# A bias of the experts moved from VectorE to TensorE, with wider rows, other dummy products and an earlier table trip

## What was changed

Rows in DRAM grow by one element, from 71 and 135 to 72 and 136 floats (288 and 544 bytes). b2 is no longer broadcast to a tile of its own: it is loaded into partition 96 of the columns of the first weights (only partitions 0 to 64 of those are used by the first products), and each second product is followed by a product of one row (ones times b2) that accumulates into the same output. VectorE's b2 additions and their two tables go. The dummy products between the phases are changed in number and in what they wait for, with new ones between the two expert phases. ScalarE's table trip is ahead of most of its pads, and pads move from GpSimd to SyncE and ScalarE.

```diff
-ONE, STD, MEAN, GAP, DEST, E1, RANK1, ACC = C, C + 1, C + 2, C + 3, C + 4, C + 5, C + 6, C + 7
-ROW0 = C + 7
+ONE, STD, MEAN, GAP, DEST, E1, RANK1, ACC = C, C + 1, C + 2, C + 3, C + 4, C + 5, C + 6, C + 8
+ROW0 = C + 8
-REGION = 112
+REGION = 110
+B2 = 96
-        b2s = sb("b2s", [P, E * C])
+        onesf = sb("onesf", [P, HALF])
-        PADS_SP, PADS_ACT = 26, 46
+        PADS_SP, PADS_ACT = 28, 56
...
-            sp.dma_start(b2s[:], b2_row.to_broadcast([P, E * C])).then_inc(weights_in, 16)
             sp.wait_ge(img_ok, PAIRS * PARTS)
             sp.dma_start(wall[:], experts).then_inc(weights_in, 16)
+            sp.wait_ge(weights_in, 16)
+            sp.dma_start(wall[B2:B2 + 1, :].rearrange("p (e c) -> p e c", c=WCOLS)[:, :, 0:C],
+                         b2_row.rearrange("o (e c) -> o e c", c=C)).then_inc(weights_in, 16)
...
             pe.wait_ge(s_pos, POS * GROUPS)
-            keep_busy(12)
-            pe.wait_ge(s_tbl, PADS)
+            keep_busy(18)
+            pe.wait_ge(tbl_in_row, 16)
+            for p in range(HOMES):
+                pe.wait_ge(s_sent[p], GROUPS // HOMES * TILES * 16)
             keep_busy(6)
-            pe.wait_ge(s_tbl, TBL)
-            keep_busy(6)
-            pe.wait_ge(tbl_in_row, 16)
-            keep_busy(2)
+            pe.wait_ge(filled, 16 * (PADS_ACT + 1))
+            pe.wait_ge(filled_pool, 16 * (EXT - PADS_ACT))
+            keep_busy(8)
...
-                        m = pe.matmul(bank[half, k // 2 * C:(k // 2 + 1) * C],
+                        pe.matmul(bank[half, k // 2 * C:(k // 2 + 1) * C],
                                       hid[r % 2][:, k * HALF:(k + 1) * HALF],
-                                      wst[r % 4][:, k, HID:WCOLS], start=True, stop=True)
+                                      wst[r % 4][:, k, HID:WCOLS], start=True, stop=False, skip_group_check=True)
+                        m = pe.matmul(bank[half, k // 2 * C:(k // 2 + 1) * C], onesf[B2:B2 + 1, :],
+                                      wst[r % 4][B2:B2 + 1, k, 0:C], start=False, stop=True, skip_group_check=True)
...
             units(pe, (0, turn_unit(a_in, UH * 16, a_turn, a_xT)), (1, hidden_a), (2, outs_a))
+            keep_busy(8)
+            pe.wait_ge(a_y, UNITS)
+            keep_busy(4)
+            for r in range(RING):
+                pe.wait_ge(a_sent[r], LAPS * UB * 16)
+            keep_busy(4)
             units(pe, (0, turn_unit(b_in, 16, b_turn, b_xT)), (1, hidden_b), (2, outs_b))
...
+            v.memset(crow[:], 0.0).then_inc(zeroed, 1)
+            v.memset(onesf[:], 1.0).then_inc(zeroed, 1)
+            for p in range(HOMES):
+                v.memset(rows[p][:], 0.0).then_inc(zeroed, 1)
...
-            def add_b2(n, r, table, weight, done):
-                v.load(owners, tbl_row[0:1, table, bass.ds(unit(n, r) * UH, UH)])
-                for k in range(UH):
-                    e = v.snap(owners[k], min_val=0, max_val=(E - 1) * C)
-                    half = slice(k % 2 * HALF, (k % 2 + 1) * HALF)
-                    acc = xin[r][half, k // 2, ACC:ROW1]
-                    m = v.scalar_tensor_tensor(acc, b2s[half, bass.ds(e, C)], weight(k // 2)[half], acc,
-                                               ALU.mult, ALU.add)
-                m.then_inc(done, 1)
...
-            units(v, (0, stage_unit(0, a_ymm, a_wv)), (0, route_unit), (0, gates_unit), (1, b2_unit_a), (2, y_unit_a))
+            units(v, (0, stage_unit(0, a_ymm, a_wv)), (0, route_unit), (0, gates_unit), (2, y_unit_a))
...
-            units(v, (0, stage_unit(3, b_ymm, b_wv)), (0, dest_unit), (0, b2_unit_b), (2, y_unit_b))
+            units(v, (0, stage_unit(2, b_ymm, b_wv)), (0, dest_unit), (2, y_unit_b))
...
             act.wait_ge(s_tbl, TBL)
-            act.dma_start(tbl_dram[0:3].rearrange("a p k -> p a k"), tbl_i[:, 0:3, :]).then_inc(tbl_out, 16)
-            pad_extents(act, PADS_SP + 8, PADS_ACT, filled)
+            act.dma_start(tbl_dram[0:2].rearrange("a p k -> p a k"), tbl_i[:, 0:2, :]).then_inc(tbl_out, 16)
+            pad_extents(act, PADS_SP + 8, PADS_SP + 12, filled)
             act.wait_ge(tbl_out, 16)
-            act.dma_start(tbl_row[:, 0:3], tbl_dram[0:3].rearrange("a p k -> a (p k)").unsqueeze(0)
+            act.dma_start(tbl_row[:, 0:2], tbl_dram[0:2].rearrange("a p k -> a (p k)").unsqueeze(0)
                           ).then_inc(tbl_in_row, 16)
+            pad_extents(act, PADS_SP + 12, PADS_ACT, filled)
```

More of the change, by code:

```diff
@@ L146, in tower @@
         slots1 = nc.dram_tensor("second_rows", [SLOTS1, ROW1], F32, kind="Internal").ap()
-        tbl_dram = nc.dram_tensor("half_table", [5, P, TK], I32, kind="Internal").ap()
+        tbl_dram = nc.dram_tensor("half_table", [3, P, TK], I32, kind="Internal").ap()
         out_rows = out.rearrange("b n c -> (b n) c")
@@ L218, in tower @@
         tbl_f = sb("tbl_f", [P, 3, TK])
-        tbl_i = sb("tbl_i", [P, 5, TK], I32)
-        tbl_row = sb("tbl_row", [1, 5, P * TK], I32)
+        tbl_i = sb("tbl_i", [P, 3, TK], I32)
+        tbl_row = sb("tbl_row", [1, 3, P * TK], I32)
         pad_row = sb("pad_row", [1, EXT], I32)
@@ L333, in tower @@
         a_ymm = sem("a_ymm")
-        a_b2 = sem("a_b2")
         a_y = sem("a_y")
@@ L345, in tower @@
         b_ymm = sem("b_ymm")
-        b_b2 = sem("b_b2")
         b_y = sem("b_y")
@@ L351, in tower @@
         PADS = 10 + SPARES
-        TBL = PADS + 18
+        TBL = PADS + 17
         SETUP_V = 5 + TAPS - EARLY
@@ L480, in _ @@
                 load_a(0, r)
-            sp.wait_ge(s_dense, 10)
-            sp.dma_start(tbl_dram[3:5].rearrange("a p k -> p a k"), tbl_i[:, 3:5, :]).then_inc(tbl1_out, 16)
+            sp.wait_ge(s_dense, 9)
+            sp.dma_start(tbl_dram[2:3].rearrange("a p k -> p a k"), tbl_i[:, 2:3, :]).then_inc(tbl1_out, 16)
             sp.wait_ge(tbl1_out, 16)
-            sp.dma_start(tbl_row[:, 3:5], tbl_dram[3:5].rearrange("a p k -> a (p k)").unsqueeze(0)
+            sp.dma_start(tbl_row[:, 2:3], tbl_dram[2:3].rearrange("a p k -> a (p k)").unsqueeze(0)
                          ).then_inc(tbl1_in_row, 16)
@@ L788, in _ @@
             v.memset(zero[:], 0.0).then_inc(zeroed, 1)
+            v.memset(crow[:], 0.0).then_inc(zeroed, 1)
+            v.memset(onesf[:], 1.0).then_inc(zeroed, 1)
+            for p in range(HOMES):
+                v.memset(rows[p][:], 0.0).then_inc(zeroed, 1)
+            v.wait_ge(zeroed, 16)
             v.memset(crow[:, ONE:ONE + 1], 1.0).then_inc(zeroed, 1)
@@ L1124, in move_on @@
                 m(7)
-            v.wait_ge(zeroed, 15)
+            v.wait_ge(zeroed, 21)
             v.wait_ge(img_ok, PARTS)
@@ L1172, in _ @@
             v.tensor_scalar(tbl_i[:, 0, :], tbl_f[:, 0, :], float(WCOLS), None, ALU.mult).then_inc(s_tbl, 1)
-            v.tensor_scalar(tbl_i[:, 2, :], tbl_f[:, 0, :], float(C), None, ALU.mult).then_inc(s_tbl, 1)
             b(PADS + 15)
@@ L1196, in _ @@
             d(8)
-            v.tensor_scalar(tbl_i[:, 3, :], tbl_f[:, 2, :], float(E - 1), float(WCOLS), ALU.min, ALU.mult
-                            ).then_inc(s_dense, 1)
-            v.tensor_scalar(tbl_i[:, 4, :], tbl_f[:, 2, :], float(E - 1), float(C), ALU.min, ALU.mult
+            v.tensor_scalar(tbl_i[:, 2, :], tbl_f[:, 2, :], float(E - 1), float(WCOLS), ALU.min, ALU.mult
                             ).then_inc(s_dense, 1)
@@ L1260, in add_y, with y_unit_a @@
                 m.then_inc(done, 1)
-            def b2_unit_a(n, r):
+            def y_unit_a(n, r):
                 u = unit(n, r)
@@ L1279, in dest_unit @@
                 v.tensor_copy(ydst[r][:].unsqueeze(2), xin[r][:, :, DEST:DEST + 1]).then_inc(b_dst, 1)
-            def b2_unit_b(n, r):
-                add_b2(n, r, 4, lambda k: xin[r][:, k, GAP:GAP + 1], b_b2)
             def y_unit_b(n, r):
                 u = unit(n, r)
-                v.wait_ge(b_b2, u + 1)
                 v.wait_ge(b_ymm, u + 1)
                 add_y(n, r, lambda k: xin[r][:, k, GAP:GAP + 1], b_ymm, b_y)
-            units(v, (0, stage_unit(3, b_ymm, b_wv)), (0, dest_unit), (0, b2_unit_b), (2, y_unit_b))
+            units(v, (0, stage_unit(2, b_ymm, b_wv)), (0, dest_unit), (2, y_unit_b))
         @block.scalar
@@ L1461, in _ @@
             act.wait_ge(tbl1_in_row, 16)
-            units(act, (0, stages(3, b_ymm, b_ws)), (0, copies(b_turn, b_hmm, b_xT)), (1, relus(b_hmm, b_ymm, b_hid)))
+            units(act, (0, stages(2, b_ymm, b_ws)), (0, copies(b_turn, b_hmm, b_xT)), (1, relus(b_hmm, b_ymm, b_hid)))
 def kernel(**inputs):
```

## The program it belongs to

```python
logits = xf @ Wr + br
topk_logits, topk_idx = jax.lax.top_k(logits, TOP_K)          # TOP_K = 2
gates = jax.nn.softmax(topk_logits, axis=1)
combine = jnp.zeros((T, E), xf.dtype).at[jnp.arange(T)[:, None], topk_idx].add(gates)
for e in range(E):                                            # E = 64
    h = jax.nn.relu(xf @ W1[e] + b1[e])                       # 64 -> 128
    y = h @ W2[e] + b2[e]                                     # 128 -> 64
    out = out + combine[:, e:e + 1] * y
```

## The kernel as it stood

| what | value |
|---|---|
| time, median of 3 runs | 915.91 us (914.03 to 918.79) |
| the profiled execution: time, span | 914.4 us, 912.7 us |
| TensorE busy, share of the span | 84% |
| VectorE, ScalarE, GpSimd busy | 73%, 51%, 52% |
| granted TensorE clock, mean | 0.689 |
| clock at 100 to 200 us (dense stage) | 1.00 |
| clock at 370 to 380 us (dummies, TensorE busy throughout) | 1.00 |
| clock at 400 to 900 us (both expert phases) | 0.50 |
| phase A, phase B | about 381 to 660 us, 676 to 905 us |
| VectorE, b2 additions (640 of 283 ns) | 180.8 us |

### Profiler output for the unedited kernel

One profiled execution on the slowest core, in us unless ns is written; L12 is line 12 of the kernel. 1 busy time (PEld: TensorE's weight loads), 2 busy tenths in 40 slices (PEclk: granted clock), 3 DMA queues, 4 the chain that ended last, 5 costly groups with the idle time before them and its releaser, 6 DMA issues.

```text
span 912.7 us, 18963 instructions
## 1 busy us (share of the span) xinstructions
PE 768.3 (84%) x4734; PEld 628.1 (69%) x4734; DVE 662.6 (73%) x2500; ACT 463.3 (51%) x1606; POOL 474.0 (52%) x473
## 2 busy tenths in 40 slices
PE   2799999999999755668788887879729999999992
PEld 1367667666766552267688887768629999999992
DVE  4258999999999968068787887878826676666661
ACT  3466566556655620166566665655415544454440
POOL 0000455445534556506565565656645777777775
PEclk9899999999999976955555555555555555555555
DMA  8299960000000001212222222222031223222210
GB/s 271 76 316 180 168 98 21 15 16 17 21 15 15 18 18 36 53 28 67 52 62 64 58 58 56 58 62 62 27 94 45 70 73 82 69 69 69 73 31 0
DMA packets 89873, 61.22 MB, mean 67 GB/s; under 512 B 40201, under 2 KB 82260, under 8 KB 89540
## 3 DMA queue, kind: packets, MB, share of 16 engines
q1 hardware_dynamic: 72818, 41.91, 21.6%
q0 software_dynamic: 14976, 18.11, 6.7%
q10 hardware_dynamic: 2002, 0.37, 0.2%
HBM read 30.33 MB, written 33.22 MB: 70 GB/s over the span
## 4 chain that ended last, share of the span: by engine, by line
PE 50%; SPq 14%; DVE 11%; issue 10%; POOL 6%; DVEq 3%; DMA 2%; ACT 1%; POOLq 1%; ACTq 0%
SPq L477 11%; PE ps_conv L578 9%; PE ps_q L751 7%; PE ps_k L751 6%; POOL out L544 3%; DVE img L1251 3%; PE ps_o L665 2%; PE ps_tok L737 2%; PE ps_q L640 2%; PE ps_p L763 2%; PE ps_v L763 2%; PE ps_conv L737 2%; PE ps_p L652 2%; SPq L471 2%; PE ps_conv L581 2%
## 5 line engine op out<-in xcount | busy, mean ns | idle before, releaser
L519 POOL DMA_INDIRECT slot_rows<-rows,posi x128 | 143.5, 1121 | 199.5 <-DVE rows L954 163.5
L535 POOL DMA_INDIRECT second_rows<-img,ydst x160 | 162.2, 1014 | 133.6 <-DVE img L1258 95.3
L1251 DVE SCALAR_TENSOR_TENSOR img<-b2s,img 64x64 f32<-64x64 f32 x640 | 180.8, 283 | 59.4 <-DVE img L1231 23.8
L544 POOL DMA_INDIRECT out<-img,ydst x160 | 156.8, 980 | 75.2 <-issue 57.7
L1454 ACT COPY work<-wall 128x192 f32 x240 | 64.8, 348 | 79.8 <-issue 41.3
L1345 ACT ACTIVATE norms<-norms 128x64 f32<-128x64 f32 x256 | 61.6, 244 | 60.1 <-DVE norms L989 60.1
L578 PE MATMUL ps_conv<-img,wtap 128*128 128x512 f32 x192 | 89.0, 614 | 0.5 <-DVE ctop L860 0.5
L737 PE MATMUL ps_conv<-kc,img 128*65 128x128 f32 x160 | 44.6, 434 | 43.2 <-DMA img<-slot_rows 24.2
L751 PE MATMUL ps_q<-img,work 65*128 65x64 f32 x320 | 70.8, 416 | 7.7 <-ACT img L1432 6.2
L751 PEld LDWEIGHTS ps_q<-img,work 65*128 65x128 f32 x320 | 70.5, 333 | 9.2 <-ACT img L1432 6.9
L751 PE MATMUL ps_k<-img 65*128 65x64 f32 x320 | 71.0, 417 | 4.1 <-issue 4.1
(11 more groups left out here) (232 smaller groups left out, 1539.5 us busy)
## 6 DMA issues: line engine op xcount, KB each, us to landing
second_rows<-empty SPq DMA_DIRECT2D x1, 10800.0 KB, 86.6
img<-second_rows SPq DMA_DIRECT2D x40, 270.0 KB, 2.8
wall<-experts SPq DMA_DIRECT2D x1, 6144.0 KB, 20.3
img<-slot_rows SPq DMA_DIRECT2D x320, 17.8 KB
wall<-x SPq DMA_DIRECT2D x8, 512.0 KB, 10.1
second_rows<-img,ydst POOLq DMA_INDIRECT x160, 2.3
out<-img,ydst POOLq DMA_INDIRECT x160
b2s<-b_row SPq DMA_DIRECT2D x1, 2048.0 KB, 15.3
```

Of the source, the lines that this page charges most:

```text
L519: nc.gpsimd.indirect_dma_start(slots, bass.IndirectOffsetOnAxis(posi[home(g)][:, t:t + 1], 0), rows[home(g)][:, t, :], None).then_inc(s_se ...
L535: nc.gpsimd.indirect_dma_start(slots1, bass.IndirectOffsetOnAxis(ydst[r][:, k:k + 1], 0), xin[r][:, k, :], None, bounds_check=last_slot, o ...
L544: nc.gpsimd.indirect_dma_start(out_rows, bass.IndirectOffsetOnAxis(ydst[r][:, k:k + 1], 0), xin[r][:, k, ACC:ROW1], None, bounds_check=las ...
L1251: m = v.scalar_tensor_tensor(acc, b2s[half, bass.ds(e, C)], weight(k // 2)[half], acc, ALU.mult, ALU.add)
```

## Timing with the edit

The edit cost 40.8% of the run time.

The changed kernel takes 1289.38 us (median of 4 runs, 1288.83 to 1291.42) beside 915.39 us before (4 runs): 1.4079 times as long (95% interval 1.405 to 1.4109), 374 us more. The profiled executions have spans of 1287.2 us and 912.7 us. The forecast was 957 us with a range of 873 to 990.

The account below looks back on a forecast made before the run. The prediction took TensorE at its low clock to bound the expert phases. Second phase +48 us, first +4 us and 4 to 6 us back from pads gave +47 us, about 960 us; it stated 957 us, range 873 to 990.

Parts of the forecast that it names:

- TensorE as the bound, and its clock: Both expert phases: TensorE at 1.2 GHz paces the second, comes to pace the first; dummies don't keep the clock full.
- The price of a b2 product: Each expert unit: eight b2 products cost 1.05 us like second products, taken as 1.2 us; 6.6 us a unit.
- The guess about shared columns: b2 products share output columns with the product before, so eight were taken at 1.2 us instead of 1.05 us.
- VectorE's additions: little to gain: First expert phase: freed VectorE time buys little, since SyncE's issues alone need 6.00 us a unit.
- SyncE's issues need 6.0 us a unit: First expert phase: SyncE's issues alone take 6.00 us a unit, limiting what freed VectorE time gains.
- VectorE paced the first phase: First expert phase before the change: about 6.5 us a unit at VectorE's pace, about 278 us for 40 with ends.
- Fewer pads on GpSimd: Ahead of the first expert phase: ten pads fewer, about 0.6 us each, give 4 to 6 us back.
- The sum: Whole kernel: +48 us second phase, +4 us first, 4 to 6 us back ahead; +47 us, about 960 us.
- strongest case for the other side: Gapless dummies keep both phases at full clock; SyncE's 6.00 and GpSimd's 5.4 us a unit pace them: about 877 us.

Follow-up runs that it names:

- two and two: Changed kernel with second products for lower and upper columns, then the two one-row b2 products for the same two, repeated through each unit: 1036.31 us.

## Afterwards

### Why the forecast had the direction and missed the size

The forecast was 957 us, with a chance of 0.51 for slower; the kernel took 1289.4 us. The engine that it named is the one that the work lands on; the price that it gave the new products is wrong.

**The main cause.** A product of one row behind each 128-row product takes TensorE's overlap away. Before, two neighbouring second products, one for each half of the output columns, started 0.007 us apart and ran side by side; after the change none did, and each product started 0.40 us after the one before it. At the low clock the sixteen products of a unit took 6.46 us where eight second products had taken 1.05 us; the unit grew from 5.40 to 10.81 us, in both expert phases, 80 units in all. With the b2 products left out (b2 is then added nowhere) and the rest of the change in place the kernel took 898.0 us, so they cost 391 us of the 1289.4 us. With the same products in the same order but over all 128 rows sixteen took 1.96 us and the kernel 891.4 us, partly at a higher clock; with all b2 products behind the second products of their unit it took 949.9 us at the low clock. With 32 rows in place of one it took 1290.2 us, and with each product a sum of its own 1290.2 us: neither the single row nor the accumulation is the cause.

**TensorE as the bound, and its clock: held.** The forecast said that TensorE paces the second phase at 1.2 GHz and would come to pace the first, and that dummy products would not save the phases from the low clock. The granted clock was 0.50 in the middle of both phases after the change. The Trainium skill, page "TensorE: Matmul & The Clock Gate", section "What's actually happening", gives the same two levels, 1.2 and 2.4 GHz, and the trace agrees: full speed or half of it. Ahead of the first phase the clock rose and fell as the forecast said: TensorE was busy 0.53 us of 392 to 396 us, waiting for transfers, and the clock stood at 0.50 in 396 to 400 us. The second phase started at full clock at 845.5 us and lost it too, at 0.71 in 850 to 854 us and 0.50 from 854 us, with TensorE busy 3.24 us of 846 to 850 us and all the time from there. For that the forecast had no reason, and the trace doesn't say why.

**The price of a b2 product: the step that failed.** The forecast took the eight new products at the price of the second products, 1.05 us a unit, and 1.2 us to be safe for columns shared with the product before. Measured: +5.41 us a unit. The price of 0.13 us for a second product is that of a stream of products of equal rows, not of a product wherever it stands. The 1.05 us itself was right for eight one-row products in a row (1.05 us measured with them behind, and 949.9 us in all, near the forecast); taking turns they cost 0.40 us each. What the forecast left out was what they do to the 128-row products that they interrupt, which went from 0.13 to 0.40 us each. The guess about shared columns was wrong in kind too: 128-row pairs into the same columns ran at 1.96 us for sixteen, while pairs of unlike rows that share no columns (two and two) took 3.28 us for sixteen.

The Trainium skill, page "TensorE: Matmul & The Clock Gate", section "Part 3: Packing small matmuls — row/col tiling", says that a weight load overlaps with products in flight only where their row groups differ. This case differs from it: in 700 to 800 us of the kernel before, TensorE's products were busy for all 100 us and its weight loads for 95.66 us beside them, and eight products over the same 128 rows took 1.05 us. What lost the overlap here is a neighbour whose rows lie within those of the long product but are not the same.

**VectorE's additions: little to gain, held.** Without b2 products, so with VectorE free of the 640 additions and the rest of the change in place, the first phase ran from 411.6 to 660.5 us by GpSimd's transfers, 248.9 in place of 265.4 us; the second took 213.6 in place of 214.1 us, since TensorE's 5.4 us a unit paced it before and without them. How much of the 16.5 us is VectorE's alone was not tried apart. The forecast's reading that SyncE's issues need 6.0 us a unit stands: without b2 products the register loads of two units on SyncE's queue are 6.08 us apart.

```profile
502.05 0.53 SPq L472
...
508.13 0.53 SPq L472
```

Its reading that VectorE paced the first phase is half of it: in the chain of waits of the kernel before, SyncE's transfer issues (L477) hold 65.6% of 440 to 540 us, and only from 540 to 640 us do VectorE's operations lead, the b2 additions with 19.1%.

**Fewer pads on GpSimd: missed.** The forecast counted 4 to 6 us back ahead of the first phase. The pads had moved to ScalarE's queue, which now ended last in place of GpSimd's, and nothing came back. The chain of waits, first of the kernel before, then of the changed kernel:

```profile
378.21 2.44 DMA slot_rows<-empty
380.71 0.54 SPq L471
```

```profile
378.39 0.48 ACTq L424
379.04 0.48 ACTq L424
379.68 1.74 DMA slot_rows<-empty
381.44 0.54 SPq L472
```

SyncE began to load the first phase's rows 0.7 us later than before, and 3.5 us later (384.20 us) with the b2 products left out. GpSimd's first transfer came 6.0 us later after the change (408.2 to 414.2 us): 0.7 us of it are this start, the other 5.3 us the longer first units.

**The sum.** Forecast +47 us; measured +374 us. By the first and last transfers of each phase: first phase +154.8 us (forecast +4), second +206.1 us (forecast +48), ahead of and between them +13.5 us (forecast -5). Both phases now take 420.2 us at TensorE's pace; the cost is smaller in the first because SyncE and VectorE had held it above TensorE's 5.4 us a unit. The forecast's own terms add up to 916 + 47 = 963 us, not to the 957 us that it states. In its strongest case for the other side, a full clock in both phases, the 15 us saved in the second phase don't follow from its rows: they name 5.40 us a unit before and 5.4 us then. Nor are those 5.4 us a floor of GpSimd's: in the run over all 128 rows its transfers of the second phase took 205.7 us from first to last, 8.4 us less than before.

### What to carry to other kernels

Price a product on TensorE by the sequence that it stands in. Before you put small products of few rows between full ones, look at which rows each neighbour uses: keep those of equal rows together, or pad the small one with zero weights to the rows of its neighbour. Here that made sixteen products 1.96 us in place of 6.46 us and the kernel 891 us in place of 1289 us, 2.9% below the 917.7 us of the kernel before beside it. A part of this is a clock that rose, which no run explains: at the low clock alone a unit of 6.3 us would be longer than the 5.4 us before. Where work moves to another queue, ask which queue ends last afterwards; the pads taken from GpSimd only made ScalarE's queue the last.

### What the runs showed that was not expected

The kernel with more work on TensorE was the faster one: with the b2 products over 128 rows it took 891.4 us in its one run, without them 898.0 us (897.3 to 900.0). The windows of the former differ in the granted clock:

```profile
400.00:500.00 100.00, 87.40 (x758) 83.33 (x760) 45.69 (x189) 61.99 (x196) 54.22 (x55) 0.57 0.24 58
700.00:800.00 100.00, 93.19 (x1111) 89.06 (x1112) 30.30 (x149) 57.50 (x174) 76.24 (x79) 0.78 0.29 78
```

In 700 to 800 us the mean granted clock was 0.78, where the run without b2 products stood at 0.50 with TensorE busy 100% of the time in place of 93%. TensorE got through 1111 records there instead of 663: about 21 units of 52 records in place of 18 of 36. At 2.4 GHz the chain showed four records of the sixteen products in 0.12 us; at 1.2 GHz they take 0.21 us.

```profile
800.24 0.12 PE ps_p L768 x4
800.36 0.12 PE ps_p L765 x4
```

By low-clock pieces alone a unit would be 1.05 + 3.31 + 1.96 = 6.3 us and the second phase about 250 us; it took 882.5 - 676.8 = 205.7 us. So eight more full products a unit went along with a clock that rose again within the phase. Why it rose was not tried apart from that, nor why it stayed at 0.50 with one-row products.
